# Query and key rows exchanged on VectorE instead of multiplied a second time

## The edit

The weight for q, k and v has three blocks of 256 columns instead of five, and the eight jobs "qs" and "ks" are gone from TensorE. VectorE takes the plain product out of PSUM twice: a shuffle writes it to `ropes` with neighbouring partitions exchanged, and a product with the cosines writes `ropec`; then it multiplies `ropes` by the sines in place. The GpSimd sums stay. A step's gate and up products become two jobs; the weight columns are laid out so that the gate needs the first two pieces of an expert's weight and the up product the first four, where both needed four. Some waits are added before jobs that write banks of `scores`. Every order of jobs is kept but for the jobs that are gone and GpSimd's places of q and k.

```diff
-QKV = 5 * D
+QKV = 3 * D
...
-QKV_FIRST = [job for c in range(DK) for job in chunk(0, c, ("q", "qs", "k", "ks"))] + [("v", t) for t in range(TPH)]
+QKV_FIRST = [job for c in range(DK) for job in chunk(0, c, ("q", "k"))] + [("v", t) for t in range(TPH)]
...
     order += [("scores", 0), ("tok", 7), ("mix", 0), ("rT", 0), ("x1T", 4), ("x1T", 5), ("x1T", 6), ("proj", 0)]
     order += [("scores", 1), ("v", 4), ("x1T", 7), ("mix", 1), ("rT", 1), ("v", 5)] + chunk(1, 0, ("q",))
-    order += [("proj", 1)] + chunk(1, 0, ("qs",))
-    order += [("scores", 2)] + chunk(1, 0, ("k",)) + [("mix", 2), ("rT", 2)] + chunk(1, 0, ("ks",))
+    order += [("proj", 1)]
+    order += [("scores", 2)] + chunk(1, 0, ("k",)) + [("mix", 2), ("rT", 2)]
     order += [("x2T", 0), ("proj", 2)] + chunk(1, 1, ("q",))
-    order += [("scores", 3)] + chunk(1, 1, ("qs",)) + [("mix", 3), ("rT", 3)] + chunk(1, 1, ("k",))
-    order += [("x2T", 1), ("proj", 3)] + chunk(1, 1, ("ks",)) + [("v", 6), ("x2T", 2), ("v", 7)]
-    order += [("scores", 4), ("x2T", 3), ("mix", 4), ("rT", 4), ("logits", 0), ("proj", 4), ("gu", 0)]
-    order += [("scores", 5), ("gu", 1), ("mix", 5), ("rT", 5), ("gu", 2), ("proj", 5), ("x2T", 4), ("lgT", 0)]
-    order += [("scores", 6), ("gu", 3), ("mix", 6), ("rT", 6), ("gu", 4), ("proj", 6), ("x2T", 5)]
+    order += [("scores", 3)] + [("mix", 3), ("rT", 3)] + chunk(1, 1, ("k",))
+    order += [("x2T", 1), ("proj", 3)] + [("v", 6), ("x2T", 2), ("v", 7)]
+    order += [("scores", 4), ("x2T", 3), ("mix", 4), ("rT", 4), ("logits", 0), ("proj", 4), ("ga", 0), ("up", 0)]
+    order += [("scores", 5), ("ga", 1), ("up", 1), ("mix", 5), ("rT", 5), ("ga", 2), ("up", 2), ("proj", 5), ("x2T", 4), ("lgT", 0)]
+    order += [("scores", 6), ("ga", 3), ("up", 3), ("mix", 6), ("rT", 6), ("ga", 4), ("up", 4), ("proj", 6), ("x2T", 5)]
     order += [("scores", 7), ("dn", (0, 0)), ("mix", 7), ("rT", 7), ("dn", (0, 1)), ("proj", 7), ("x2T", 6)]
-    order += [("dn", (0, 2)), ("dn", (0, 3)), ("gu", 5), ("x2T", 7), ("gu", 6), ("logits", 1), ("gu", 7), ("cTf", 0)]
-    order += [("gu", 8), ("lgT", 1), ("gu", 9)] + unit("dn", 1) + [("gu", 10), ("downb", 0), ("gu", 11), ("downb", 1)]
-    order += [("gu", 12), ("cTf", 1), ("gu", 13)] + unit("dn", 2) + [("downb", 2), ("gu", 14), ("downb", 3)]
+    order += [("dn", (0, 2)), ("dn", (0, 3)), ("ga", 5), ("up", 5), ("x2T", 7), ("ga", 6), ("up", 6), ("logits", 1), ("ga", 7), ("up", 7), ("cTf", 0)]
+    order += [("ga", 8), ("up", 8), ("lgT", 1), ("ga", 9), ("up", 9)] + unit("dn", 1) + [("ga", 10), ("up", 10), ("downb", 0), ("ga", 11), ("up", 11), ("downb", 1)]
+    order += [("ga", 12), ("up", 12), ("cTf", 1), ("ga", 13), ("up", 13)] + unit("dn", 2) + [("downb", 2), ("ga", 14), ("up", 14), ("downb", 3)]
...
     order += [("den", 0), ("tok", 7), ("mix", 0), ("x1T", 4), ("x1T", 5), ("x1T", 6), ("proj", 0), ("norm2", 0)]
-    order += [("den", 1), ("x1T", 7), ("mix", 1)] + chunk(1, 0, ("q",)) + [("proj", 1)] + chunk(1, 0, ("qs",))
-    order += [("norm2", 1), ("den", 2)] + chunk(1, 0, ("k",)) + [("mix", 2)] + chunk(1, 0, ("ks",))
+    order += [("den", 1), ("x1T", 7), ("mix", 1)] + chunk(1, 0, ("q",)) + [("proj", 1)]
+    order += [("norm2", 1), ("den", 2)] + chunk(1, 0, ("k",)) + [("mix", 2)]
     order += [("x2T", 0), ("proj", 2)] + chunk(1, 1, ("q",)) + [("norm2", 2)]
-    order += [("den", 3)] + chunk(1, 1, ("qs",)) + [("mix", 3)] + chunk(1, 1, ("k",))
-    order += [("x2T", 1), ("proj", 3)] + chunk(1, 1, ("ks",)) + [("norm2", 3), ("x2T", 2)]
+    order += [("den", 3)] + [("mix", 3)] + chunk(1, 1, ("k",))
+    order += [("x2T", 1), ("proj", 3)] + [("norm2", 3), ("x2T", 2)]
...
-    order += [("proj", 1)] + chunk(1, 0, ("qs",)) + [("norm2", 1)] + chunk(1, 0, ("ks",)) + pieces(0, 1)
-    order += [("rw", 0), ("proj", 2), ("norm2", 2)] + pieces(0, 2) + chunk(1, 1, ("qs",)) + [("beta", 5)]
-    order += [("proj", 3)] + chunk(1, 1, ("ks",)) + [("norm2", 3)] + pieces(0, 3, 4) + [("beta", 6)] + pieces(0, 5)
+    order += [("proj", 1)] + chunk(1, 0, ("q",)) + [("norm2", 1)] + chunk(1, 0, ("k",)) + pieces(0, 1)
+    order += [("rw", 0), ("proj", 2), ("norm2", 2)] + pieces(0, 2) + chunk(1, 1, ("q",)) + [("beta", 5)]
+    order += [("proj", 3)] + chunk(1, 1, ("k",)) + [("norm2", 3)] + pieces(0, 3, 4) + [("beta", 6)] + pieces(0, 5)
...
                 if place[job] >= RING:
-                    pe.wait_ge(y_ready, mixes(job))
+                    pe.wait_ge(exped, count_before("scores", job))
+                    pe.wait_ge(y_ready, count_before("mix", job))
+
+            def quiet(job, count):
+
+                for b, n in enumerate(held(job)[0:count]):
+                    if n:
+                        pe.wait_ge(free[RING + b], n)
 
             def split_product(dst, wh, wl, xhi, xlo, first, last):
 
...
                     pe.wait_ge(whi_ready, e * PIECES + pieces)
                     pe.wait_ge(wlo_ready, e * PIECES + pieces)
 
-            def gate_up(p):
+            def gate_up(p, src):
                 m = p % IC
                 e, half = unit_of(p)
-                split_weights(p, GU_PIECES)
-                for src, ps in ((0, gate_ps), (1, up_ps)):
-                    if p == 0:
-                        pe.wait_ge(free[src], through_ring[src])
-                    else:
-                        pe.wait_ge((gate_done, up_done)[src], p if p <= PREFIX else p - 1)
-                    if p == PREFIX + 1:
-                        pe.wait_ge(free[RING + src], total[RING + src])
-                        pe.wait_ge(y_ready, NT)
-                    for c in range(DK):
-                        col = c * 2 * INNER + src * INNER + m * P
-                        last = split_product(ps[buffer_of(p)], whi[e % 2][:, col:col + P], wlo[e % 2][:, col:col + P],
-                                             xh[:, c, half * HALF:(half + 1) * HALF],
-                                             xl[:, c, half * HALF:(half + 1) * HALF], c == 0, c == DK - 1)
-                    last.then_inc(gu_ready, 1)
+                split_weights(p, (src + 1) * DK)
+                if p == 0:
+                    pe.wait_ge(free[src], through_ring[src])
+                else:
+                    pe.wait_ge((gate_done, up_done)[src], p if p <= PREFIX else p - 1)
+                if p == PREFIX + 1:
+                    pe.wait_ge(free[RING + src], total[RING + src])
+                    pe.wait_ge(y_ready, NT)
+                for c in range(DK):
+                    col = (src * DK + c) * INNER + m * P
+                    last = split_product((gate_ps, up_ps)[src][buffer_of(p)], whi[e % 2][:, col:col + P],
+                                         wlo[e % 2][:, col:col + P], xh[:, c, half * HALF:(half + 1) * HALF],
+                                         xl[:, c, half * HALF:(half + 1) * HALF], c == 0, c == DK - 1)
+                last.then_inc(gu_ready, 1)
 
...
-                elif kind in ("qs", "ks"):
+                elif kind in ("q", "k"):
                     half, c = at
-                    taken(pool, (kind[0], at))
-                    taken(pool, (kind, at))
-                    b = "qk".index(kind[0])
-                    if kind == "qs":
+                    pool.wait_ge(turned, turns.index((kind, at)) + 1)
+                    b = "qk".index(kind)
+                    if kind == "q":
...
-                elif kind in ("q", "qs", "k", "ks"):
+                elif kind in ("q", "k"):
                     half, c = at
+                    b = "qk".index(kind)
                     if kind == "q" and half == 0 and c == 0:
                         dve.wait_ge(const_in, 16)
                     arrived(dve, job)
-                    if kind in "qk":
-                        dve.wait_ge(freed(job), through[job] - 1)
-                    earlier = [n for n, s in enumerate(sums[0:sums.index((kind[0] + "s", at))]) if s[0][0] == kind[0]]
+                    dve.wait_ge(freed(job), through[job] - 1)
+                    earlier = [n for n, s in enumerate(sums[0:sums.index(job)]) if s[0] == kind]
                     if earlier:
                         dve.wait_ge(roped, earlier[-1] + 1)
-                    dst = (ropes if kind[1:] else ropec)[:, "qk".index(kind[0])]
-                    nc.vector.tensor_tensor(dst.rearrange("p (b s) -> p b s", s=SEQ),
-                                            bank(job).rearrange("p (b s) -> p b s", s=SEQ),
-                                            table(C_SIN if kind[1:] else C_COS), ALU.mult).then_inc(freed(job), 1)
+                    by_image = [a.rearrange("p (b s) -> p b s", s=SEQ) for a in (ropec[:, b], ropes[:, b], bank(job))]
+                    links[0] += 1
+                    nc.vector.stream_shuffle(ropes[:, b], bank(job), [i ^ 1 for i in range(32)]).then_inc(chain, 1)
+                    nc.vector.tensor_tensor(by_image[0], by_image[2], table(C_COS), ALU.mult).then_inc(freed(job), 1)
+                    dve.wait_ge(chain, links[0])
```

(60 more changed lines are left out.)

## The program it belongs to

```python
# tokens: 64 images x 16 patches = 1024 tokens of 256
h = patches @ W.T + b + pos_emb
# attention on layernorm(h); 16 heads of 16
q, k, v = split(n @ w_in.T)
x_odd, x_even = x[..., ::2], x[..., 1::2]              # apply_rope(x), x = q or k
x_sin = stack([-x_even, x_odd], -1).reshape(x.shape)
rope = x * cos + x_sin * sin
att_num = exp(q_rope @ k_rope.T / 4)
att_den = sum(exp(q @ k.T / 4))
h = h + layernorm((att_num / att_den) @ v @ w_out.T + n) * gamma + beta
# 8 experts of 512, top 4 of the router, on layernorm(h)
gate, up = split(n2 @ gate_up.T + bias)
out = ((clip(up) + 1) * min(gate, 7) * sigmoid(1.702 * gate)) @ down.T + down_bias
h = h + sum(out * combine)
```

## Baseline

| what | value |
|---|---|
| median of 3 runs | 412.87 us (411.71 to 413.05) |
| profiled execution | 412.77 us, span 411.0 us |
| TensorE busy in the span | 378.3 us (92%) |
| chain of waits, share on TensorE | 88% |
| TensorE busy from 0 to 30 us | 23.13 us |
| TensorE busy from 30 to 40 us | 10.00 us |
| TensorE busy from 160 to 411 us | 247.33 of 251.00 us |
| granted clock from 30 to 80 us, 80 to 90, 90 to 100 | 1.00, 0.94, 0.72 |

### Profiler output for the unedited kernel

One profiled execution on the slowest core, in us unless ns is written; L12 is line 12 of the kernel. 1 busy time (PEld: TensorE's weight loads), 2 busy tenths in 40 slices (PEclk: granted clock), 3 DMA queues, 4 the chain that ended last, 5 costly groups with the idle time before them and its releaser, 6 DMA issues.

```text
span 411.0 us, 9536 instructions
## 1 busy us (share of the span) xinstructions
PE 378.3 (92%) x3980; PEld 322.9 (79%) x3980; DVE 237.0 (58%) x454; ACT 147.7 (36%) x255; POOL 208.5 (51%) x196
## 2 busy tenths in 40 slices
PE   4989978879785878999999999999999999999996
PEld 3868766657664766978888888888888888888886
DVE  0655347645763676684665646655557465564654
ACT  1313324245461333343433424343433343342321
POOL 2687436873573442336646635645563653653331
PEclk9999999988968899999999999999999999999999
DMA  8940101102111150003111202220210000000011
GB/s 255 347 114 0 54 5 29 42 18 78 29 30 51 29 180 1 2 0 79 30 48 51 79 26 51 53 53 26 67 63 1 2 1 2 0 2 0 2 38 66
DMA packets 10863, 20.57 MB, mean 50 GB/s; under 512 B 1338, under 2 KB 3140, under 8 KB 10692
## 3 DMA queue, kind: packets, MB, share of 16 engines
q1 hardware_dynamic: 10820, 19.96, 16.0%
HBM read 18.91 MB, written 1.05 MB: 49 GB/s over the span
## 4 chain that ended last, share of the span: by engine, by line
PE 88%; DVE 5%; issue 4%; ACT 1%; DMA 1%; POOL 0%; DVEq 0%; SPq 0%; POOLq 0%
PE bank L412 12%; PE bank L413 11%; PE bank L414 11%; PE bank L493 6%; PE scores L412 6%; PE scores L413 5%; PE scores L414 5%; PE bank L446 5%; PE bank L448 4%; PE bank L447 4%; PE scores L447 3%; PE scores L446 3%; PE scores L448 3%; PE scores L554 3%; PE scores L568 2%
## 5 line engine op out<-in xcount | busy, mean ns | idle before, releaser
L772 POOL TENSOR_TENSOR halves<-first,halves 128x512 fp32r<-128x512 f32 x63 | 82.1, 1304 | 128.2 <-ACT halves L700 111.1
L694 ACT ACTIVATE first<-first 128x512 f32<-128x512 f32 x64 | 40.5, 633 | 146.0 <-DVE first L924 146.0
L924 DVE TENSOR_SCALAR first<-bank,bias 128x512 f32<-128x512 f32 x40 | 30.0, 750 | 66.1 <-PE bank L414 66.1
L412 PE MATMUL bank<-xh,whi 128*128 128x512 f32 x160 | 65.1, 407 | 3.0 <-issue 3.0
L762 POOL TENSOR_TENSOR wlo<-raw,whi 128x512 fp32r<-128x512 f32 x48 | 61.8, 1291 | 8.0 <-ACT whi L679 8.0
L413 PE MATMUL bank<-xl,whi 128*128 128x512 f32 x160 | 63.7, 398 | 0.0
L414 PE MATMUL bank<-xh,wlo 128*128 128x512 f32 x160 | 63.3, 396 | 0.0
L700 ACT CAST halves<-first 128x512 fp32r<-128x512 f32 x64 | 39.6, 619 | 31.9 <-DVE first L937 23.8
L937 DVE SCALAR_TENSOR_TENSOR first<-first 128x512 f32<-128x512 f32 x64 | 46.9, 733 | 0.1
L446 PE MATMUL bank<-whi,halves 128*128 128x256 f32 x152 | 43.8, 288 | 2.1 <-DVE h L917 2.1
L447 PE MATMUL bank<-wlo,halves 128*128 128x256 f32 x152 | 43.4, 286 | 0.0
(11 more groups left out here) (142 smaller groups left out, 747.4 us busy)
## 6 DMA issues: line engine op xcount, KB each, us to landing
raw<-in_wffn SPq DMA_DIRECT2D x40, 256.0 KB, 2.7
raw<-in_x SPq DMA_DIRECT2D x8, 384.0 KB, 6.0
raw<-in_wffn SPq DMA_DIRECT2D x8, 260.0 KB, 2.7
raw<-in_wqkv SPq DMA_DIRECT2D x1, 1280.0 KB, 8.7
out<-h SPq DMA_DIRECT2D x8, 128.0 KB, 1.8
second<-in_wtok SPq DMA_DIRECT2D x2, 384.0 KB, 5.0
wo<-in_wo SPq DMA_DIRECT2D x1, 256.0 KB
pos<-in_pos SPq DMA_DIRECT2D x1, 128.0 KB, 5.9
```

The costliest lines, as they stand in the source:

```text
L412: nc.tensor.matmul(dst, wh, xhi, start=first, stop=False)
L694: nc.scalar.activation(swish[:, at % 2], gate[:, at % 2], ACT.Silu, scale=ALPHA)\
L772: nc.gpsimd.tensor_tensor(al[:, at % 4], act[:, at % 2], ah[:, at % 4].bitcast(F32), ALU.subtract).then_inc(al_ready, 1)
L924: nc.vector.tensor_scalar(gate[:, at % 2], gate_ps[buffer_of(at)], bias[e % 2][:, at % IC:at % IC + 1], LIMIT, ALU.add, ALU.min).then_inc( ...
```

## Expected

TensorE was taken as the limit from 160 us, unchanged; between 28 and 135 us it alternates with other engines' chains. Gains of 0.6, about 1 and about 2 us made 3.5 us less: 409.5 us, range 405.5 to 413.0.

## Measured

The kernel now needs 1.4% more time.

The changed kernel takes 418.19 us (median of 4 runs, 416.56 to 418.76); the kernel before took 412.29 us beside it. The ratio is 1.0138, 95% interval 1.0098 to 1.0178: slower by 1.4%, 5.9 us. TensorE has 48 matmuls less to do, and its busy time hardly fell, 377.7 us for 378.3.

What follows compares the result with a forecast made beforehand.

Steps and rivals of the forecast that it cites:

- First half: Before the scores of tile 0: of 5.5 us of removed products 0.6 us gained, scores near 42.3 us, TensorE idle some 5 us.
- GpSimd's sum for a q: First half, GpSimd's passes for one q product: 1.29 plus twice 0.70, so 2.7 us.
- the pass of 0.69 that was assumed: First half, VectorE: the shuffle costs as much as a product, 0.69 us a pass, three passes some 2.1 us.
- Second half: Four removed products: 1.4 us and 0.5 us gained, one nothing, about 1 us lost before a key sum; sum about 1 us.
- the idleness that it foresaw: TensorE idle for some 5 us in the first half, as most of the removed products' time becomes waiting.
- Gate and up split: The 3.0 us wait before a gate product: its six matmuls run inside the wait, needing two weight pieces, about 2 us gained.
- The way to the other side: 5 us of idleness lower TensorE's clock, longer VectorE passes delay norms: costs 4 us, gives 414 us; slower 0.14.

## Review

### Why the prediction was wrong

The main cause of the loss: TensorE's clock. With eight products gone and three VectorE passes instead of two for each product that is left, TensorE waits five times for 1.6 to 2.5 us between 35 and 93 us, and its clock is at the lower level in long stretches of the attention that follows. When 39 matmuls that nobody reads were laid into those waits, and nothing else was changed, the kernel took 411.75 us instead of 418.19 (0.998 of the kernel before, 0.9955 to 1.0004, instead of 1.0138), with the mean clock of the profiled run at 0.969 instead of 0.939. Nothing waits for the values of these matmuls; apart from the clock, what they do is take time and banks of the ring.

The longer passes are the second half of it. With the shuffle left out, the sine pass back at its old place and reading PSUM, and the products still gone, the loss was not there either (412.54 us, ratio 0.998, 0.9952 to 1.0009), at a clock as low as the changed kernel's (0.76 from 42 to 95 us, for 0.79). So the clock falls without the third pass too. There the idleness and the low clock used up the 11 us saved, but made no loss; with the longer passes on top the kernel is slower. From the first product to the scores of tile 0, for one, it took 12.2 us there and 14.2 us in the changed kernel. As either remedy by itself takes the whole loss away, the loss can't be divided into a share for each.

The chain of waits shows what the lower level costs. In the changed kernel, the scores of tile 0, and further on the projection of tile 2 with the product behind it (start us, us, what):

```profile
42.25 1.01 PE scores L551 x4
43.26 1.90 PE scores L560 x120
...
71.75 2.05 PE bank L591 x4
73.80 0.43 PE bank L420
74.23 0.43 PE bank L421
```

The same stages with the waits filled, where the matmuls of L586 are the useless ones:

```profile
43.16 0.59 PE scores L552 x4
43.75 1.40 PE scores L561 x82
...
70.10 2.13 PE bank L586 x5
72.23 0.92 PE bank L599 x4
73.15 0.24 PE bank L421
```

The scores take 0.59 and 1.40 us in place of 1.01 and 1.90, the projection 0.92 in place of 2.05, a matmul of the product 0.24 in place of 0.43. (The scores of tile 0 are 128 matmuls of L560 or L561 in both kernels, 2.9 us in all for 2.0; the chain counts those that ended last.) The Trainium skill describes the pattern for waits for DMA in "TensorE: Matmul & The Clock Gate", section "HAM oscillation — how this bites in real kernels": idle gaps in waits let the clock fall, and the next burst starts slow, gap after gap. This trace agrees for waits for other engines, with 0.50 granted from 71 to 84 us, behind waits of 1.9, 1.2 and 1.6 us between 66 and 72 us.

What stays open: the clock behind a wait is not the same in every trace. With only the gate's wait for all four pieces put back, which alters nothing ahead of the first gate product, the first matmuls of the scores of tile 0 took 0.59 us, at the upper level, behind a wait of 2.3 us as in the changed kernel, where they took 1.01 us. And of the 5.4 us between the changed kernel's trace and the one with the waits filled, 3.7 us lie between the scores of tile 6 and the second logits (43.5 us for 39.8), where no matmul was added. The clock differed there too: the down product ahead of the second logits had a matmul each 0.21 us in the changed kernel and each 0.12 us with the waits filled; but it had one each 0.12 us with the gate's wait put back as well, where no wait was filled. What sets these later low stretches was not isolated. The change also adds waits before jobs that write banks of `scores` and moves GpSimd's sums, and no run takes these back; the loss was gone twice with them in place, so alone they do not make it.

Point by point:

- First half, predicted: four products less gain 0.6 us only, since VectorE's three passes and GpSimd's sums set the start of the scores, at 42.3 us. They start at 42.25 us, and TensorE is idle for 5.1 us from 28 us to there, where 5 us were foreseen: the mechanism is right. The 0.7 us by which the scores start earlier than before are luck: in this trace the first product starts 0.7 us earlier (28.03 for 28.76; at 28.36 and 28.43 in two kernels that differ from the changed one only behind it), and from there to the scores the changed kernel needs 14.22 us for 14.15, so four products less gained nothing. The term that was too small is GpSimd's sum for a q, 2.7 us in the prediction and 3.1 us in the trace: one of its passes met VectorE's sine pass and took 1.10 and 1.01 us in place of 0.69. The shuffle took 0.74 us, near the pass of 0.69 that was assumed. The Trainium skill has in "VectorE: DVE Perf Modes", section "The perf-mode tier table", about 2400 ns for a shuffle of 2,048 elements a partition; a quarter of that is an estimate of 0.6 us, and the trace's 0.74 us, from PSUM, lies somewhat above it.
- Second half, predicted: 1 us gained in sum. This step failed. From the scores of tile 0 to those of tile 4 it was 4.2 us more (49.8 for 45.6). The prediction counted removed products and added passes at full clock, and its sum priced the idleness that it foresaw, 5 us in the first half alone, at nothing; with the waits filled the stretch took 47.0 us, still 1.4 us more than before. By that trace, as an estimate, the sum was off by up to 2.4 us for the passes and by 2.8 us or more for the clock: some of the added matmuls stood on the path themselves, and the clock there was not as high as before (0.82 from 71 to 84 us, for 1.00).
- A place where VectorE's passes cost time: the denominators of tile 2 were started at 68.16 us in place of 66.40, though the scores of that tile began 1.9 us earlier. Ahead of them VectorE has three passes for the first q instead of two, and two of its operations met a GpSimd pass: the sine pass took 1.24 us in place of 0.68, and the residual of tile 1 took 1.42 us in place of 0.47. With the passes of three products moved further back in VectorE's order, the residual took 0.48 us again.
- The passes and the clock are not two separate sums. With VectorE's order altered so that the passes of three products of the second half came later, the kernel took 415.69 us; on top of filled waits the same order gained nothing (411.46 us for 411.75), which these runs do not explain. Without the third pass, the saving of 11 us of products also left the time where it was before the change, at a clock of 0.941 in the profiled run: it went into idleness and slow matmuls.
- Gate and up split, predicted: 2 us gained. In its stretch, from the scores of tile 6 to those of tile 7, the mechanism holds: 22.6 us when the gate waits for all pieces, 19.8 us when it waits for two, with the wait itself at 2.4 and 1.0 us. Of that little or nothing reached the end: the next stretch was 2.5 us longer (23.6 for 21.2), with the slow down product in it, and the kernel with the gate waiting took 419.78 us against 418.19, with intervals that overlap.
- The way to the other side, predicted: idleness lowers the clock and the time is 414 us, with a chance of 0.14 for slower. That was what happened, and it cost more, 418.2 us. The evidence was in the trace before: a wait of 2.4 us at 88 us was followed by a granted clock of 0.72, while the change was expected to leave TensorE idle for 5 us in the first half alone. With that it should have been the likeliest case, and not the rival.

### What to carry to other kernels

Where TensorE alternates with chains through other engines, its work between them is also what holds its clock up: count a removed product there as a gain only if no wait takes its place, and price a new wait of some microseconds by the matmuls behind it at half speed. A cheap test is to lay matmuls that nobody reads into the waits: if the kernel becomes faster, the clock has a part in the loss. Where the waits come from longer passes on another engine, look at what stands behind those passes in that engine's order, and at what GpSimd reads beside it, before looking at the sum of its busy time.

### What the runs showed of the hardware

Useless work made a kernel faster: 39 matmuls of 128x512 in waits were worth 6.4 us, and eight whole products put back, 11 us of TensorE time, 4 to 5 us.

A VectorE pass took up to 1.24 us in place of 0.68 where GpSimd worked on SBUF beside it. In the changed kernel's timeline the sine pass of the first q of the second half and the residual of tile 1, which read two operands in SBUF, and the GpSimd passes that they met (start us, us, engine, line):

```profile
62.02 1.27 POOL L769 TENSOR_TENSOR wlo<-raw,whi 128x512 fp32r<-128x512 f32 x1
...
62.60 1.24 DVE L841 TENSOR_TENSOR ropes<-ropes,const 128x512 f32<-128x512 f32 x1
...
65.83 1.26 POOL L744 TENSOR_TENSOR ropec<-ropec,ropes 128x512 f32<-128x512 f32 x1
...
65.95 1.42 DVE L871 SCALAR_TENSOR_TENSOR h<-z,rstd,h 128x256 f32<-128x256 f32 x1 [0.51 <-DVE z L866]
```

The shuffle and the cosine pass, which read PSUM, ran from 61.39 to 62.68 us at their usual 0.73 and 0.67 us. The Trainium skill gives the rule in "SBUF — State Buffer", section "SBUF: two separate sides": a VectorE operation with two SBUF inputs and a GpSimd operation that reads SBUF hold a common port one after the other. The trace agrees: the sine pass ends 0.55 us after the GpSimd pass (63.84 and 63.29 us), and the residual, 0.47 us in the kernel before, 0.28 us after the one that it met (67.37 and 67.09 us). It works the other way round too: in the first half GpSimd's pass from 33.81 us took 1.10 us in place of 0.69 and ended 0.57 us after the sine pass that had started before it (34.91 and 34.34 us). Moving one operand from PSUM to SBUF, as the sine pass did, made it open to that.
